# Cross attention: mask added by ScalarE instead of TensorE, a joined transposition of the maxima, and a token list from one coded number per slot

**Profiler page.** One profiled execution on the slowest core, in us unless ns is written; L12 is line 12 of the kernel. 1 busy time (PEld: TensorE's weight loads), 2 busy tenths in 40 slices (PEclk: granted clock), 3 DMA queues, 4 the chain that ended last, 5 costly groups with the idle time before them and its releaser, 6 DMA issues. The chain is left out here.

```text
span 5856.2 us, 150644 instructions
## 1 busy us (share of the span) xinstructions
PE 5507.3 (94%) x45977; PEld 4313.5 (74%) x45977; DVE 4335.1 (74%) x11737; ACT 3283.8 (56%) x7315; POOL 2037.6 (35%) x1753
## 2 busy tenths in 40 slices
PE   0999999979999999799999999977899999999998
PEld 0677777757777777567777777753788888888887
DVE  7889898868888888588888888879555555455554
ACT  4788888746666666477777777747223232232322
POOL 0222222223333333234444444430334343333433
PEclk9999999989999999899999999998999999999999
DMA  5777777646666666466676767642322222222221
GB/s 154 180 181 182 183 184 182 169 135 175 173 173 175 174 173 175 115 166 181 168 181 169 179 170 180 170 113 2 71 54 41 52 50 39 51 48 41 55 38 24
DMA packets 625563, 750.63 MB, mean 128 GB/s; under 512 B 131075, under 2 KB 554188, under 8 KB 625328
## 3 DMA queue, kind: packets, MB, share of 16 engines
q1 hardware_dynamic: 568992, 679.62, 44.3%
q0 software_dynamic: 49152, 63.10, 6.7%
q10 hardware_dynamic: 7184, 5.00, 0.4%
HBM read 476.49 MB, written 272.24 MB: 128 GB/s over the span
## 5 line engine op out<-in xcount | busy, mean ns | idle before, releaser
L1489 PE MATMUL exp_res<-exp_w,exp_hT 128*128 128x256 f32 x4096 | 926.0, 380 | 0.0
L1489 PEld LDWEIGHTS exp_res<-exp_w,exp_hT 128*128 128x128 f32 x4096 | 769.8, 190 | 97.9
L1682 POOL DMA_INDIRECT out_dram<-exp_gated,exp_token x256 | 406.2, 1587 | 990.8 <-issue 357.0
L931 DVE TENSOR_REDUCE F_tops<-F_score 128x2 f32<-128x512 f32 x1024 | 684.4, 687 | 60.8 <-PE F_score L685 41.1
L822 ACT ACTIVATE F_probs<-F_scoreT 128x512 f32<-128x512 f32 x1024 | 583.7, 590 | 235.8 <-PE F_scoreT L654 235.8
L931 DVE TENSOR_REDUCE A_tops<-A_score 128x3 f32<-128x384 f32 x1024 | 531.6, 554 | 63.7 <-PE A_score L671 55.5
L1545 ACT ACTIVATE exp_lone<-exp_lead 128x256 f32<-128x256 f32 x256 | 98.3, 384 | 766.5 <-PE exp_lead L1499 747.9
L822 ACT ACTIVATE A_probs<-A_scoreT 128x384 f32<-128x384 f32 x1024 | 451.2, 488 | 23.5 <-PE A_scoreT L642 14.9
L1539 ACT ACTIVATE exp_hT<-exp_hT,exp_b 128x512 f32<-128x512 f32 x512 | 339.3, 712 | 92.6 <-DVE exp_hT L1625 92.6
L654 PE MATMUL F_scoreT<-QS,KS 98*128 98x256 bf16 x2048 | 365.3, 275 | 9.6 <-ACT F_probs L822 1.5
L685 PE MATMUL F_score<-KS,QS 96*128 96x256 bf16 x2048 | 363.4, 275 | 8.7 <-DMA KS<-d_k 7.8
(11 more groups left out here) (357 smaller groups left out, 14519.1 us busy)
## 6 DMA issues: line engine op xcount, KB each, us to landing
QS<-d_q SPq DMA_DIRECT2D x384, 192.0 KB, 3.6
KS<-d_k SPq DMA_DIRECT2D x256, 192.0 KB, 4.0
QS<-d_q SPq DMA_DIRECT2D x384, 128.0 KB, 3.9
KS<-d_k SPq DMA_DIRECT2D x256, 128.0 KB, 4.0
d_q<-A_q_parts SPq DMA_DIRECT2D x64, 384.0 KB, 3.5
d_k<-A_k_parts SPq DMA_DIRECT2D x64, 384.0 KB, 3.8
QS<-d_q SPq DMA_DIRECT2D x384, 64.0 KB, 3.6
d_q<-X_q_parts SPq DMA_DIRECT2D x64, 384.0 KB, 3.9
```

The lines of the kernel that those rows point to most:

```text
L931: nc.vector.tensor_reduce(dst, src, AX.X, ALU.max).then_inc(score_read, 1)
L1489: last = mm(res[t][:, s, :], hT[par][:, f, (2 * t + s) * P:(2 * t + s + 1) * P], w2[k][:, f, :], start=begin and f == fs[0], stop=f == BY_ ...
L1682: nc.gpsimd.indirect_dma_start(out, bass.IndirectOffsetOnAxis(token[j % (2 * XB)][:, s:s + 1], 0), gated[par][:, s, :], None, bounds_check ...
```

**Timings so far.**

| what | value |
| --- | --- |
| median of three executions | 5866.38 us |
| the profiled execution's own time | 5857.93 us |
| its span | 5856.2 us |
| PE busy | 5507.3 us, 94% |
| PE weight load busy | 4313.5 us, 74% |
| DVE busy | 4335.1 us, 74% |
| ACT busy | 3283.8 us, 56% |
| POOL busy | 2037.6 us, 35% |
| first and last start of a product into the X score banks | 1227.5 and 2405.0 us |

**Computes.**

```python
# self-attention (16 heads of 16): causal, linear layers on fake-quantised data
x = x + attn(layernorm(x))
# cross attention on ctx_1024, 120 rows to a sequence
q = (x @ Wq) ; k, v = split(context @ Wkv)
attn = einsum('bhnd,bhmd->bhnm', q, k) * scale
attn = where(mask[:, None, :, :], -finfo.max, attn)
attn = softmax over the keys and one added zero, which is dropped again
out = einsum('bhnm,bhmd->bhnd', attn, v) @ Wproj + bproj
# experts: capacity C = ceil(0.25 * T), 8 experts, the best two of each token
logits = x @ wr
top1 = argmax(softmax(logits)) ; top2 = argmax(logits without top1)
loc1 = cumsum(one_hot(top1), axis=0) - 1
loc2 = cumsum(one_hot(top2), axis=0) - 1 + one_hot(top1).sum(0)
# a token whose loc is below C goes to slot loc of its expert's buffer
buf[top, loc] = x ; h = relu(buf @ w1 + b1) ; y = (h @ w2 + b2) * 0.8
out = g1 * y[top1, loc1] + g2 * y[top2, loc2]
```

**Change tried.** In kind X, TensorE no longer adds the mask to the score banks. A new ScalarE step `seed` copies the mask, broadcast over the two heads, from SBUF into the score bank, and the score products accumulate on it without a start flag; one product writes each of the three banks once at the start of the stage. The seed waits until VectorE has read the bank, and the score products wait for the seed. The mask in the transposed scores stays with TensorE. The lists of steps of kind X are in another order on all engines, and the steps `k_rest` (ScalarE, GpSimd) run for another block of the pipeline (`SHIFTED`). In all three kinds `rowsA` and `rowsB` transpose 32 columns at once instead of 16 twice, and the copy after it takes 32 x 128 elements instead of 16 x 256. In routing, several copies and passes over 128 x 1024 elements are gone; the running counts read PSUM directly, and the one-hot matrices are bfloat16. In the list of tokens each slot gets one coded number (token row in the mantissa, tile in the exponent) from one product per unit instead of two, and ScalarE builds the matrices of every sixth unit by `Abs` and `Relu`.

```diff
@@ -311,14 +311,14 @@
...
-        "SP": ("fetch loadB k_store refetch q_store mload rowsB loadA ctxT stats rowsA proj"),
-        "PE": ("v maxima pv3 attend rowsB maxima attend tok0 maxima tok1 attend xT1 maxima ctxT aT attend pv0 yT "
-              "maxima xT0 maxima wo q k attend attend rowsA proj pv1 maxima attend pv2 maxima attend"),
-        "ACT": ("evac3 q_rest rowsB attend attend xT1 ctxT aT yT evac0 xT0 attend attend q k rowsA attend k_rest "
-              "attend evac1 attend evac2 attend"),
-        "DVE": ("topB v maxima maxima mcopy tok0 tok1 norm maxima maxima topA wo maxima stats aggr var maxima c0 "
-              "c1 proj c2 c3 c4 c5 c6 c7 maxima c8 maxima c9 c10 apply"),
-        "POOL": ("fetch q_rest refetch mload q k k_rest"),
+        "SP": ("fetch loadB mload rowsB q_store refetch k_store ctxT stats loadA rowsA proj"),
+        "PE": ("v pv3 attend maxima rowsB maxima tok0 attend tok1 maxima xT0 attend ctxT aT maxima xT1 attend yT "
+              "q maxima maxima wo attend pv0 k attend proj rowsA pv1 maxima attend pv2 maxima attend"),
+        "ACT": ("seed seed evac3 q_rest rowsB attend seed k_rest attend xT0 seed ctxT aT xT1 seed yT seed attend "
+              "q attend seed attend attend evac0 k rowsA evac1 seed attend evac2 attend"),
+        "DVE": ("mcopy topB v maxima tok0 tok1 norm maxima maxima maxima topA wo stats maxima aggr maxima var c0 "
+              "c1 c2 proj c3 c4 c5 maxima c6 c7 c8 maxima c9 c10 apply"),
+        "POOL": ("q_rest k_rest mload fetch q refetch k"),
...
 SHIFTED = {"A": {},
-           "X": {"loadB": 1, "q_store": 2, "q_rest": 2, "k_store": 2},
+           "X": {"loadB": 1, "q_store": 2, "q_rest": 2, "k_store": 2, "k_rest": 2},
...
-    LAG = {"loadA": 2, "loadB": 2, "mload": 2, "mcopy": 1, "v": 1, "maxima": 1, "topA": 1, "topB": 0, "rowsA": 1, "rowsB": 0,
+    LAG = {"loadA": 2, "loadB": 2, "mload": 2, "mcopy": 1, "v": 1, "maxima": 1, "seed": 1, "topA": 1, "topB": 0, "rowsA": 1, "rowsB": 0,
...
-        top_parts = [sb(f"top_parts{i}", [P, 2, 2, H // 2], BF16) for i in range(2)]
-        top_rows = [sb(f"top_rows{i}", [H, 256], BF16) for i in range(2)]
+        top_parts = [sb(f"top_parts{i}", [P, 2, H // 2, 2], BF16) for i in range(2)]
+        top_rows = [sb(f"top_rows{i}", [2 * H, P], BF16) for i in range(2)]
...
+                if kind == "X":
+                    for s in score:
+                        mm(s[:, 0:2 * HB * KN], ident_b[:, :], C["wT"][:, 0, :, :].rearrange("p c n -> p (c n)")[:, 0:2 * HB * KN],
+                           start=True, stop=True).then_inc(opened, 1)
...
                             s = score[i % SB]
                             if i % (G // 2) == 0:
                                 pe.wait_ge(stack_in[i // (G // 2)], LOADS * (g + 1))
-                            if i == 0 and kind == "X":
-                                pe.wait_ge(mask_ready, g + 1)
-                            need(pe, score_read, earlier(g, i, SB))
+                            if kind == "X":
+                                pe.wait_ge(seeded, G * g + i + 1)
+                            else:
+                                need(pe, score_read, earlier(g, i, SB))
...
                             elif kind == "X":
-                                for u in range(HB):
-                                    mm(s[:, 2 * u * KN:2 * (u + 1) * KN].rearrange("p (n k) -> p n k", n=2), ident_b[:, :],
-                                       mask[gp][:, :, 0:KN], start=u == 0,
-                                       stop=False, skip_group_check=True)
                                 for u in range(HB):
                                     for n in range(2):
                                         last = mm(s[:, (2 * u + n) * KN:(2 * u + n + 1) * KN],
@@ -775,9 +776,8 @@
...
-                            for j in range(2):
-                                last = nc.tensor.transpose(Wb[0:H, j * P:(j + 1) * P], top_parts["AB".index(name[4])]
-                                                           [:, j, :, :].rearrange("p a h -> p (a h)"), ident_b[:, :])
+                            last = nc.tensor.transpose(Wb[0:2 * H, 0:P], top_parts["AB".index(name[4])][:, :, :, :]
+                                                       .rearrange("p a h j -> p (a h j)"), ident_b[:, :])
...
+                if kind == "X":
+                    act.wait_ge(opened, SB)
                 for b, par in iterations(act):
                     for name, i, g, gp in steps(b, par, "ACT"):
+                        if name == "seed":
+                            if i == 0:
+                                act.wait_ge(mask_ready, g + 1)
+                            need(act, score_read, earlier(g, i, SB))
+                            nc.scalar.activation(score[i % SB][:, 0:2 * HB * KN].rearrange("p (u n k) -> p u n k", u=HB, n=2),
+                                                 mask[gp][:, :, 0:KN].unsqueeze(1).broadcast_to([P, HB, 2, KN]), ACT.Copy)\
+                                .then_inc(seeded, 1)
...
                             h = "AB".index(name[4])
                             need(act, rows_in[h], 16 * g)
-                            last = nc.scalar.activation(top_rows[h][:, :], Wb[0:H, 0:256], ACT.Copy)
+                            last = nc.scalar.activation(top_rows[h][:, :], Wb[0:2 * H, 0:P], ACT.Copy)
...
                                 chain.step(nc.vector.tensor_tensor(tops[:, 1, hs], tops[:, 1, hs], tops[:, 2, hs], ALU.max))
-                            chain.step(nc.vector.tensor_copy(top_parts[h][:, :, 0, :], tops[:, 0:2, hs]))
-                            chain.step(nc.vector.tensor_tensor(top_parts[h][:, :, 1, :], tops[:, 0:2, hs], top_parts[h][:, :, 0, :],
-                                                               ALU.subtract))
+                            leading, rest = (top_parts[h][:, a, :, :].rearrange("p h j -> p j h") for a in range(2))
+                            chain.step(nc.vector.tensor_copy(leading, tops[:, 0:2, hs]))
+                            chain.step(nc.vector.tensor_tensor(rest, tops[:, 0:2, hs], leading, ALU.subtract))
...
-        one = [sb(f"one{i}", [P, NT, NE]) for i in range(2)]
-        one_b = [sb(f"one_b{i}", [P, NT, NE], BF16) for i in range(2)]
+        one = [sb(f"one{i}", [P, NT, NE], BF16) for i in range(2)]
...
-        run = [sb(f"run{i}", [P, NT, NE]) for i in range(2)]
+        run = [sb(f"run{i}", [P, NT + 1, NE]) for i in range(2)]
...
+        def by_expert(t):
+            return t[:, :, :].rearrange("p a (n e) -> p (a n) e", e=NE)
+
+        def earlier_tiles(i):
+            return run[i][:, 0:NT, :].rearrange("p n e -> p (n e)").rearrange("p (a w) -> p a w", a=HALF)
...
-                    pe.wait_ge(hot, i + 1)
+                    pe.wait_ge(link, CHOSEN[i])
                     for a in range(HALF):
-                        m = flat(one_b[i])[:, a * W:(a + 1) * W]
+                        m = flat(one[i])[:, a * W:(a + 1) * W]
                         nc.tensor.matmul(inside[i][:, a, 0:W], C["below"][:, :], m, start=True, stop=True)
                         last = nc.tensor.matmul(whole[i][:, a, 0:W], C["ones_b"][:, :], m, start=True, stop=True)
...
-                chain.step(v.tensor_copy(flat(first), flat(L)))
+                v.memset(run[0][:, 0, :], 0.0)
                 down3 = down[:, :].unsqueeze(1).broadcast_to([P, NT, NE])
                 for i in range(2):
-
-                    chain.step(v.tensor_reduce(top[i][:, :], first[:, :, :], AX.X, ALU.max))
-                    chain.step(v.tensor_tensor(hit[:, :, :], first[:, :, :], wide(top[i]), ALU.is_equal))
+                    scores = (L, first)[i]
+                    chain.step(v.tensor_reduce(top[i][:, :], scores[:, :, :], AX.X, ALU.max))
+                    chain.step(v.tensor_tensor(hit[:, :, :], scores[:, :, :], wide(top[i]), ALU.is_equal))
                     chain.step(v.tensor_tensor(hit[:, :, :], hit[:, :, :], down3, ALU.mult))
                     chain.step(v.tensor_reduce(rank[i][:, :], hit[:, :, :], AX.X, ALU.max))
                     chain.step(v.tensor_tensor(one[i][:, :, :], wide(rank[i]), down3, ALU.is_equal))
-                    v.tensor_copy(flat(one_b[i]), flat(one[i])).then_inc(hot, 1)
+                    assert chain.done == CHOSEN[i]
                     if i == 0:
-                        chain.step(v.scalar_tensor_tensor(flat(first), flat(one[0]), -3e38, flat(first), ALU.mult, ALU.add))
...
                 for i in range(2):
                     dve.wait_ge(counted, i + 1)
-                    chain.step(v.tensor_copy(halves(hit), cols(whole[i])))
+                    if i == 1:
+                        chain.step(v.tensor_copy(run[1][:, 0, :], run[0][:, NT, :]))
                     for e in range(NE):
-                        last = v.tensor_tensor_scan(run[i][:, :, e], ones[:, :], hit[:, :, e], 0.0, ALU.mult, ALU.add)
+                        before = 0.0 if i == 0 else run[0][:, NT, e:e + 1]
```

(129 more changed lines are left out.)

**Estimate beforehand.** TensorE bounds cross attention before; afterwards three engines within a microsecond give 16.8 us a block. Savings of 110 (cross attention) + 24 (self-attention) + 15 (list) + 7 (routing) = 156 us give 5710 us, 8 times in 10 between 5655 and 5780.

**Outcome.** Faster: a run takes 1.7% less time than it did.

The changed kernel takes 5763.98 us (median of four, 5761.26 to 5767.26) beside 5865.18 us for the kernel before: ratio 0.9829, 95% interval 0.9812 to 0.9846, 101 us less. The profiled execution took 5762.09 us.

The account below looks back on a forecast made before the run.

Parts of the forecast that it names:

- TensorE sets the pace and is full: Cross attention before the change: TensorE is the limit, busy 148.84 of 150 us, and full in blocks of 18.5 us.
- A mask product is worth 188 ns, the 16 of a block 3.0 us: Cross attention: removing 16 mask products a block, at 188 ns each, frees 3.0 us of TensorE's time.
- the 15.1 us forecast: Cross attention: TensorE's need per block after losing the mask products (3.0 us) and two small transposition products (0.3 us).
- ScalarE will need 16.1 us and be the tightest engine: Cross attention: eight mask copies add 4.8 us to ScalarE's 11.4 us a block; TensorE needs 15.1 us, VectorE 15.2 us.
- the 0.60 us forecast: Cross attention: each ScalarE mask copy priced like the exponential over a bank of the same size, 595 ns.
- 16.8 us a block, 110 us in the stage: Cross attention: a block falls to 16.8 us, 1.7 us less in each of 64 blocks, 110 us in all.
- The loss to fixed order: Cross attention: three engines within a microsecond of each other work in fixed order, so a block takes 16.8 us.
- The joined transposition is worth 12 us in each self-attention stage: Self-attention stages: losing two small products saves up to 18 us each, counted as 12 each, 24 us together.
- The list of tokens takes 156 us and loses 15: List of tokens: 256 units take 156 us on VectorE; keeping five of six saves 26 us, counted as 15.
- the 611 ns of its two durations: List of tokens: VectorE builds both matrices of a unit in 320 + 291 ns, the price used per unit.
- Routing loses 7 us: Routing: about seven passes over 1024 columns, around 1.2 us each, go away, saving 7 us.
- The feared way to a slower kernel: Cross attention: ScalarE stands at each copy for VectorE's reduction; 21.4 us blocks, about 6005 us in all; slower, chance 0.04.

**Why the prediction was right on the side and 54 us too far.**

The kernel came to 5764 us where 5710 us was forecast; the range reached from 5655 to 5780 us. The main cause of the gain is cross attention, 65 of the 96 us by which the profiled span fell, and it has two parts: the new order of the engines' steps, and the mask products that left TensorE. A block is one of the 64 sequences of cross attention; its time went from 18.55 to 17.48 us. With only the joined transposition, routing and the list of tokens changed, the kernel took 0.9940 of its old time and a block 18.49 us. The new order of steps on top, with the mask still on TensorE, brought 0.9888 and 18.07 us. Moving the mask to ScalarE on top of that brought 0.9829 and 17.48 us. So about 35 us of the 101 are the smaller edits, 30 us the order and 35 us the move of the mask (each within about 10 us); a block lost 0.06, 0.42 and 0.59 us. Step by step:

- **TensorE sets the pace and is full.** Half right. Its busy share was 99% before (148.84 of 150 us), but it was not packed: the new order with the same mask products needed 18.07 us a block where the old order with them took 18.49 us. In the old order TensorE stood at a transposition of the maxima until VectorE had split them, in 20 of 48 blocks and for 0.20 us a block on average, and in the new order it never did; the other half of the gain was not traced to a wait. In the new order each of the 48 blocks took between 18.05 and 18.07 us, where in the old order they took from 17.68 to 19.44 us. That suggests that TensorE is packed in the new order, but does not show it. A score or mask product is recorded with 216 or 268 ns (medians) and the next starts 0.06 or 0.11 us after it, so gaps shorter than that overlap do not show as idle time. Leaving the mask products out altogether gave only 0.47 us a block in the old order (18.02 us) and 0.71 us in the new one (17.36 us), since waits took the place of the rest. The Trainium skill ("Perfetto Trace Analysis", section "Identifying the Most-Contended Engine") says that TensorE's busy share is not a good measure of how close a kernel is to the best it could reach; these runs agree, with 0.42 us a block found at 99% busy.
- **A mask product is worth 188 ns, the 16 of a block 3.0 us.** This step failed. The group's busy time divided by its count charges a product with time in which its neighbours run too. From start to start a mask product holds TensorE for 106 ns, 1.70 us a block. Taken from 18.07 us, as if TensorE were packed there, that leaves 16.4 us for TensorE, an estimate, not the 15.1 us forecast.
- **ScalarE will need 16.1 us and be the tightest engine.** Wrong. It was busy for 296.37 of 350 us, 14.8 us of a 17.48 us block. Without the copies it was busy for 229.81 of 350 us, 11.4 us of a 17.36 us block, so the eight copies added 3.4 us, 0.43 us each and not the 0.60 us forecast, since its operations overlap at their ends too (a copy of 0.57 us at 1708.87 us is followed by the next operation at 1709.37 us). Leaving out all its mask copies changed a block from 17.48 to 17.36 us, and from 17.02 to 17.06 us once TensorE's wait for the rows' transfer, told next, was gone: the new work on ScalarE costs 0.12 us a block at most.
- **16.8 us a block, 110 us in the stage.** Measured 17.48 us and 65 us. The loss to fixed order was expected, but its place was not: SyncE issues the store of k (the keys of the context) late, six loads of the stacks of queries and keys that TensorE reads wait for it, and the transfer of the maxima's rows, which TensorE needs for the transposed scores, stands behind them, so TensorE waits 0.43 us a block. With the store of k one place earlier in SyncE's list a block took 17.02 us and the kernel 5736.4 us, 28 us less. The other 0.6 us down to 16.4 us is not in ScalarE's load (17.06 us without it). By the starts of TensorE's products it is spread over several places of 0.2 us and less, and single blocks took as little as 16.77 us; what TensorE waits for there was not settled.
- **The joined transposition is worth 12 us in each self-attention stage.** Too high: 4.9 us in the first, and 8.7 us from the end of cross attention to the end of the last block's attention. It was priced with busy time per product as well.
- **The list of tokens takes 156 us and loses 15.** The gain was 17.0 us, but from another base, so the close number is partly luck. The old loop of 256 units (128 tokens and one of their two choices each) took 107 us (3989.0 to 4096.0 us), 0.42 us a unit, not the 611 ns of its two durations added. A unit of VectorE takes 0.42 us after the change as well, so the multiplication moved to the wider operation cost nothing, and 42 of 256 units gone to ScalarE are 17.6 us.
- **Routing loses 7 us.** From the first reduction over the logits to the first operation of the list VectorE took 51.2 us before and 44.3 us after, 6.9 us less. The stretch around it gave back most of it: the end of the last attention stage up to that reduction grew from 39.7 to 42.8 us, and the setup of the list from 2.1 to 3.4 us. The experts took 2.5 us more, which was not forecast and stays open.
- **The feared way to a slower kernel**, ScalarE standing at each copy until VectorE had read the bank, did not occur: the copies waited for VectorE for 1.3 us in 20 blocks.

The errors pointed in opposite directions: a mask product was priced 1.8 times too dear (188 against 106 ns), ScalarE's load was taken too heavy, and the worth of the new order was not counted at all. That they nearly met is luck: with the old order kept and TensorE rid of the mask products, and nothing put on ScalarE in their place, the kernel took 5794 us, outside the range that was forecast.

**What to carry to other kernels.**

Price an operation that is to be removed by the distance from its start to the next start on a packed stretch, not by its duration and not by the busy time of its group over the count; the same holds for work that another engine is to take on (a copy recorded with 0.57 us added 0.43 us to ScalarE). A busy share of 99% on TensorE does not say that it is packed: here a new order of steps was worth 0.42 us a block and less work 0.59 us, and the same relief gave more in the new order (0.71 us) than in the old one (0.47 us). When an engine is relieved in a pipeline of fixed lists, look next at the transfers that SyncE issues in order: here a store that others waited for, put ahead of a load that nobody waited for yet, gave 28 us.

**What was not expected of the hardware.**

- TensorE in cross attention was recorded busy for 347.14 of 350 us with 184 products a block in 18.49 us in the old order, and for 350.00 of 350 us with as many in 18.07 us in the new one; the order left the busy share where it was, within 1%, and made the block 2.3% shorter.
- VectorE's operation with two per-row numbers over 128 x 256 bfloat16 elements is recorded with 0.48 us beside 0.28 us with one, and yet a unit kept its pace of 0.42 us, since the wide one grew from start to start (0.25 us beside 0.19 us) while the 128-wide one next to it shrank (0.17 us beside 0.22 us).
- The granted clock in the loop of the list of tokens was 0.99 (2.4 GHz) before, where TensorE had two products a unit, and 0.50 (1.2 GHz) after, where it has one; VectorE set the pace there, busy for 89.00 of 89 us, and the loop was still 18 us shorter:

```profile
3990.00:4090.00 100.00, 100.00 (x479) 45.69 (x478) 100.00 (x479) 95.85 (x240) 0.00 (x0) 0.99 0.34 3
```

```profile
3908.00:3997.00 89.00, 84.75 (x254) 23.35 (x254) 89.00 (x427) 70.12 (x168) 0.00 (x0) 0.50 0.36 2
```
